# When loads and operand splits are issued in a filter-and-convolution stage ahead of a tiled linear layer

## The chip, the cores and the metric

One Trainium2 chip, one of its cores. The metric is the time of one execution in microseconds (us) on the device; lower is better. The engines are TensorE (PE in the profile, its weight loads PEld), VectorE (DVE), ScalarE (ACT), GpSimd (POOL) and SyncE (SP), which here only issues transfers. Sixteen DMA engines carry all transfers.

## The reference

Two layers with residuals, on x of shape (128, 32, 512) in float32. The first builds one filter of 512 taps for each of 32 heads, and convolves each head's rows with it, causally, with a skip term and a mask by length:

```
K = 2 * Re(sum_n Ct[h, n] * exp(dtA[h, n] * l))        # l = 0..511, 64 terms a head
y = causal_conv(x, K) + x * D;  y = y * (l < length);  x = x + y
```

The second is a linear layer 512 to 512 with a low-rank addition picked by each batch row's adapter number (32 adapters, rank 16):

```
x = x + x @ W.T + bias + (x @ A[id].T) @ B[id].T
```

## The kernel before, in words

Everything is float32. TensorE takes it as two parts in its own rounded format (a high part, and the remainder), so each operand is split: ACT copies to the rounded type, then DVE or POOL subtracts.

**Filters.** The heads come in five groups (GROUPS: heads 0-3, 4-7, 8-15, 16-23, 24-31). For a group DVE runs six steps (turns, phases, whole, fraction, multiply, scale; lines 652 to 683) and ACT a sine; TensorE multiplies (group, line 863) into 16 x 32 taps a head; ACT and DVE split the result (lines 446 to 465, 635 to 640), and ACT stores it to a padded tensor in HBM, k_pad. STEPS_AT says in which head's turn DVE does the steps of groups 3 and 4. K_AFTER says after which head of the convolution TensorE does the product of groups 2, 3 and 4; ACT stores it four heads later in its own order, which is when that head has ended.

**Convolution.** For each head SP loads a strip (line 246): 128 overlapping pieces of 4 KB of k_pad, so that the filter stands as a Toeplitz block. Six strip buffers; strip h waits until head h-6 has been multiplied, and at the first head of a group until that group's store has landed. x of two heads is one load of 512 KB (load_pair, line 221). ACT and DVE split x of a head (split_x, line 428; remainder, line 707) into one of four buffers, TensorE does 12 products for the head (head, line 875), and DVE masks the result into z_all.

**Tile stage.** Afterwards 32 tiles of 4 batch rows go through the linear layer. It needs W split (with the identity added), A split in SBUF, B split and stored to HBM as two tables of 512 rows (b_tab), from which POOL gathers 128 rows a tile. B is first loaded into the buffers that later take x_t tiles.

**What sets the order.** SP's list is one queue, written by hand as tables by head number. In the loop over heads (line 253) strip h is issued, and behind it what X_AT, A_AT, W_AT, TAB_HI_AT, TAB_LO_AT, BIAS_AT and XT_AT have for h; a store waits there for its table half. ACT's list is one loop too (line 486): the group's store, split_x(h), a sine, then SPLIT_B, SPLIT_A, SPLIT_W for h. POOL's is straight: remainders of B, of A, additions of the identity to W, remainders of W, then gathers.

Of the kernel before, what the change touches and what calls it, by code (L numbers as in the profile page):

```python
# [12 lines left out]
P = 128  # L13
# [49 lines left out]
XP = 2  # L63
# [8 lines left out]
X_AT = {1: 7, 3: 8, 6: 9, 8: 10, 10: 11, 14: 12, 16: 13, 19: 14, 21: 15}  # L72
A_AT, W_AT = {5: 0, 7: 1}, {11: 0, 13: 1}
TAB_HI_AT, TAB_LO_AT = {18: 0, 20: 1}, {22: 0, 23: 1}
BIAS_AT = 24
XT_AT = {25: 0, 26: 1, 27: 2, 28: 3}
SPLIT_B = {14: 0, 15: 1, 16: 2, 17: 3}
SPLIT_A = {18: 0, 19: 1, 20: 2, 21: 3}
SPLIT_W = {25: 0, 26: 1, 27: 2, 28: 3}
K_AFTER = {2: 1, 3: 7, 4: 13}  # L80
STEPS_AT = {3: (4, 5, 6, 7, 8, 9), 4: (10, 11, 12, 13, 14, 15)}
# [5 lines left out]
def build(nc, x_conv, x_tile, params, table, d_row, length, ids_all, w_t, bias, a_t, b_rows, row_of, out):  # L87
    ctx = ExitStack()
    with ctx:
# [83 lines left out]
        w_in = [sem(f"w_in{n}") for n in range(2)]  # L173
        a_in = [sem(f"a_in{n}") for n in range(2)]
        x_landed = [sem(f"x_landed{n}") for n in range(NH // XP)]
# [44 lines left out]
        def _(sp):  # L220
            def load_pair(n):
                sp.dma_start(z_all[:, n * XP:(n + 1) * XP, :, :].rearrange("p h c b -> p h (c b)"),
                             x_conv[:, n * XP:(n + 1) * XP, :]).then_inc(x_landed[n], 16)

            def load_half(to, src, n, done):
                c = to.shape[1] // 2
                sp.dma_start(to[:, n * c:(n + 1) * c, :], src[:, n * c:(n + 1) * c, :]).then_inc(done[n], 16)

            def store_half(e, n, part, done):
                rows = b_tab[e * AD * R:(e + 1) * AD * R, :].rearrange("(p n) l -> p n l", n=NW)  # L230
                sp.dma_start(rows[:, 2 * n:2 * n + 2, :], part[:, 2 * n:2 * n + 2, :].bitcast(F32)).then_inc(done, 16)
# [4 lines left out]
            load_pair(0)  # L236
            load_pair(1)
# [15 lines left out]
            for h in range(NH):  # L253
# [6 lines left out]
                if h in X_AT:  # L260
                    load_pair(X_AT[h])
# [3 lines left out]
                if h in A_AT:  # L265
                    load_half(a_raw, a_t, A_AT[h], a_in)
                if h in W_AT:
                    load_half(w_sb, w_t, W_AT[h], w_in)
# [39 lines left out]
        def _(pool):  # L308
# [79 lines left out]
            for c in range(LC):  # L388
                pool.wait_ge(w_in[c // 2], 16)
                d = w_sb[:, c, c * P:(c + 1) * P]  # L390
                g.tensor_tensor(d, d, eye[:, :], ALU.add).then_inc(w_eye, 1)
            pool.wait_ge(w_eye, LC)
            pool.wait_ge(tab_lo_stored, 32)
            for n in range(LC):
                split_w(n)
# [31 lines left out]
        def _(act):  # L427
            def split_x(h):

                act.wait_ge(x_landed[h // XP], 16)  # L430
# [35 lines left out]

            act.wait_ge(par_in, 16)
# [18 lines left out]
            for h in range(XS, NH):  # L486
# [12 lines left out]
                if h in SPLIT_A:  # L499
                    n = SPLIT_A[h]  # L500
                    part = slice(n * AD // NW, (n + 1) * AD // NW)
                    act.wait_ge(a_in[n // 2], 16)
# [502 lines left out]
```

## Time and profile before

| | |
|---|---|
| median of 3 runs | 223.64 us (223.31 to 224.23) |
| profiled execution | 224.23 us, span 222.5 us |
| PE busy | 196.1 us (88%) |
| PEld busy | 167.4 us (75%) |
| DVE busy | 172.7 us (78%) |
| ACT busy | 114.4 us (51%) |
| POOL busy | 90.8 us (41%) |
| DMA | 56.46 MB, mean 254 GB/s over the span |
| largest lines | PE L921 (tile stage) 85.1 + 50.3 us; PE L884 (convolution) 67.8 us |

The profile shows one execution. Busy times are sums over the span, and engines overlap, so they don't add up to it. A slice of the page is one fortieth of the span, 5.56 us. L884 is line 884 of the kernel.

### The profile page before, as it was taken

To read this page: it belongs to the slowest core of one execution; us is meant where nothing else is said; L and a number is where in the kernel's file an instruction comes from. 1 tells how busy PE (TensorE), PEld (TensorE's weight loads), DVE (VectorE), ACT (ScalarE), POOL (GpSimd) and SP (SyncE) were. 2 spreads that over 40 slices of the span, in tenths; PEclk is the share of its full clock that TensorE was granted. 3 is DMA by queue.
4 is the path that set the end of the run, shared out by engine and by line. 5 is a ranking of instruction groups with operands and counts; after the bars stand their busy time and mean duration, and the time that the engine had idled before them with its cause. 6 is when DMAs were issued, how large, how long until landed. Compare 5 with 4: busy or idle time off the path is not lost.

```text
span 222.5 us, 4340 instructions
## 1 busy us (share of the span) xinstructions
PE 196.1 (88%) x1046; PEld 167.4 (75%) x1046; DVE 172.7 (78%) x374; ACT 114.4 (51%) x329; POOL 90.8 (41%) x144
## 2 busy tenths in 40 slices
PE   0065799999899889989899999999999999999993
PEld 0043699988798779977688888888888888888882
DVE  4787649978799966668999888878888888887641
ACT  2738134336364343156766766666666666666310
POOL 4820000005297075408665455545454555454300
PEclk9997589999999999999999999999999999999998
DMA  5995999899999999714566776767676767663412
GB/s 134 309 379 147 354 417 384 266 403 411 409 404 408 416 391 409 256 46 144 180 225 248 214 245 183 242 192 217 208 228 189 230 197 233 192 217 108 175 49 94
DMA packets 21537, 56.46 MB, mean 254 GB/s; under 512 B 3410, under 2 KB 3858, under 8 KB 21394
## 3 DMA queue, kind: packets, MB, share of 16 engines
q1 hardware_dynamic: 18370, 47.78, 60.0%
q0 software_dynamic: 2560, 8.39, 12.5%
q10 hardware_dynamic: 592, 0.13, 0.3%
q8 instruction: 5, 0.08, 0.1%
q14 instruction: 10, 0.08, 0.1%
HBM read 45.64 MB, written 10.65 MB: 253 GB/s over the span
## 4 chain that ended last, share of the span: by engine, by line
PE 66%; DVE 15%; DMA 11%; issue 4%; ACT 3%; ACTq 1%; POOL 0%; DVEq 0%; SPq 0%; POOLq 0%
PE y_ps L921 37%; PE z_ps L884 15%; DMA strip<-k_pad 7%; PE z_ps L909 6%; PE y_ps L930 3%; PE y_ps L931 3%; DVE z_all L716 3%; DMA k_pad<-k_sb 2%; DVE xp L710 1%; ACT xp L433 1%; DVE ee L682 1%; DMA par<-params 1%; DVE gg L677 1%; PE k_ps L870 1%; DVE work L667 1%
## 5 line engine op out<-in xcount | busy, mean ns | idle before, releaser
L921 PE MATMUL y_ps<-w_hi,xp 128*128 128x512 f32 x256 | 85.1, 393 | 0.0
L884 PE MATMUL z_ps<-xp,strip 128*128 128x512 f32 (+3 forms) x384 | 67.8, 335 | 4.3 <-DMA strip<-k_pad 4.2
L884 PEld LDWEIGHTS z_ps<-xp,strip 128*128 128x128 f32 x384 | 62.0, 202 | 10.4 <-DMA strip<-k_pad 6.2
L921 PEld LDWEIGHTS y_ps<-w_hi,xp 128*128 128x128 f32 x256 | 48.1, 188 | 9.7
L921 PE MATMUL y_ps<-w_lo,xp 128*128 128x512 f32 x128 | 50.3, 393 | 0.0
L402 POOL CAST ag<-a_hl 128x128 fp32r x64 | 24.4, 383 | 50.3 <-PE z_ps L909 34.0
L407 POOL DMA_INDIRECT b_hl<-b_tab,b_idx x32 | 38.6, 1208 | 9.6 <-issue 9.1
L516 ACT ACTIVATE ag<-a_hl 128x64 fp32r x128 | 25.6, 249 | 19.7 <-issue 19.4
L433 ACT ACTIVATE xp<-z_all 128x512 fp32r<-128x512 f32 x32 | 19.8, 627 | 28.2 <-PE z_ps L884 25.7
L803 DVE TENSOR_TENSOR a_raw<-y_ps,bias_sb 128x512 f32<-128x512 f32 x32 | 22.0, 689 | 14.3 <-issue 7.2
L716 DVE TENSOR_TENSOR z_all<-z_ps,mask 128x512 f32<-128x512 f32 (+2 forms) x33 | 22.1, 670 | 10.9 <-PE z_ps L884 10.6
L710 DVE TENSOR_TENSOR xp<-z_all,xp 128x512 fp32r<-128x512 f32 x32 | 24.6, 770 | 5.0 <-ACT xp L433 4.7
L921 PEld LDWEIGHTS y_ps<-w_lo,xp 128*128 128x128 f32 x128 | 24.0, 188 | 4.5
L536 ACT ACTIVATE h_hi<-h_m 64x128 fp32r<-64x128 f32 x64 | 19.5, 305 | 8.2 <-DVE h_m L783 6.5
L380 POOL TENSOR_TENSOR w_lo<-x_t,w_hi 128x512 fp32r<-128x512 f32 x4 | 5.4, 1362 | 44.6 <-ACT w_hi L498 44.6
L524 ACT ACTIVATE xp<-x_t 128x512 fp32r<-128x512 f32 x31 | 19.6, 632 | 7.7 <-PE y_ps L921 5.4
L909 PEld LDWEIGHTS z_ps<-xp,ag 128*128 128x128 f32 x128 | 19.5, 188 | 4.3 <-DVE z_all L716 1.2
L769 DVE TENSOR_TENSOR x_t<-x_t,z_all 128x512 f32<-128x512 f32 x31 | 21.3, 689 | 0.2 <-DVE z_all L716 0.2
L909 PE MATMUL z_ps<-xp,ag 128*128 128x256 f32 x128 | 20.4, 281 | 1.1 <-DVE xp L819 1.1
L773 DVE TENSOR_TENSOR xp<-x_t,xp 128x512 fp32r<-128x512 f32 x31 | 21.0, 677 | 0.5 <-ACT xp L524 0.5
L870 PE MATMUL k_ps<-ee,gg 128*16 128x32 f32 x64 | 2.9, 199 | 16.3 <-DVE ee L682 16.3
L529 ACT ACTIVATE h_b<-z_ps 64x256 f32<-64x256 f32 x32 | 12.1, 377 | 8.9 <-PE z_ps L909 8.4
(107 smaller groups left out, 170.0 us busy)
## 6 DMA issues: line engine op xcount, KB each, us to landing
strip<-k_pad SPq DMA_DIRECT2D x32, 512.0 KB, 10.0
z_all<-x_conv SPq DMA_DIRECT2D x16, 512.0 KB, 10.6
x_t<-x_tile SPq DMA_DIRECT2D x32, 256.0 KB, 2.7
out<-a_raw SPq DMA_DIRECT2D x32, 256.0 KB
x_t<-b_rows SPq DMA_DIRECT2D x1, 1024.0 KB, 7.2
a_raw<-a_t SPq DMA_DIRECT2D x2, 512.0 KB, 9.2
w_sb<-w_t SPq DMA_DIRECT2D x2, 512.0 KB, 10.4
b_tab<-w_hi SPq DMA_DIRECT2D x2, 512.0 KB, 10.8
```

The source lines that it names most:

```text
L402: last = g.tensor_copy(ag[:, s, :, :, q, :].rearrange("p c e r -> p e c r"), src)
L407: g.indirect_dma_start(out=b_hl[:, t % BS, :].bitcast(F32), out_offset=None, in_=b_tab, in_offset=bass.IndirectOffsetOnAxis(ap=b_idx[:, t: ...
L433: act.activation(xp[:, h % XS, :, 0, :], z_all[:, h, :, :], ACT.Copy).then_inc(xc_hi_done, 1)
L516: last = act.activation(ag[:, s, :, e, q, :], src[:, e, :, :], ACT.Copy)
L710: V.tensor_tensor(xp[:, h % XS, :, 1, :], z_all[:, h, :, :], xp[:, h % XS, :, 0, :].bitcast(F32), ALU.subtract).then_inc(xc_lo_done, 1)
L716: V.tensor_tensor(z_all[:, h, :, b0:b1], in_chunks(z_ps[:, h % ZS, :])[:, :, b0:b1], mask[:, :, b0:b1], ALU.mult).then_inc(z_masked, 1)
L769: V.tensor_tensor(xt, xt, z_rows(t), ALU.add).then_inc(x1_done, 1)
L773: V.tensor_tensor(xp[:, s % XS, :, 1, :], in_chunks(x_t[:, s % XT, :]), xp[:, s % XS, :, 0, :].bitcast(F32), ALU.subtract).then_inc(xlo_do ...
L803: V.tensor_tensor(o_sb[:, (s - 1) % OS, :], y_ps[:, (s - 1) % TS, :], bias_sb[:, :], ALU.add).then_inc(o_done, 1)
L884: last = nc.tensor.matmul(z_ps[:, h % ZS, m * P:L], strip[:, h % SS, m * P:(m + 1) * P, t], xp[:, h % XS, 0:LC - m, e, :], start=(n == 0), ...
L909: last = nc.tensor.matmul(h_ps[:, s % TS, 0:2 * P], ag[:, s % TS, c, :, :, :].rearrange("p e b r -> p (e b r)"), xp[:, s % XS, c, :, :].re ...
L921: last = nc.tensor.matmul(y_ps[:, s % TS, :], xp[:, s % XS, c, e, :], w[:, c, :], start=(n == 0), stop=False)
```

## The change

It rewrites the hand-made order of the convolution stage.
- x from head 14 on is loaded in single heads of 256 KB (18 loads) instead of pairs (9 loads), at other head numbers. A and W are loaded in quarters instead of halves. The first two pairs are issued by ACT as its first instructions instead of by SP.
- The splits of B, A and W on ACT (and so the remainders on POOL) come at other heads. POOL's remainders of W come one block behind the additions of the identity instead of after all of them.
- The table stores are issued at other heads, and rows of B lie in another order, so that a store writes single rows of 2 KB instead of two adjacent ones.
- The products of filter groups 2, 3, 4 follow heads 0, 9, 16 instead of 1, 7, 13, and DVE's steps move with them.

The same bytes are moved and the same arithmetic is done.

```diff
--- before.py
+++ after.py
@@ -69,16 +69,18 @@
 EARLY = NH - 2
 NW = 4
 PRE = 7
-X_AT = {1: 7, 3: 8, 6: 9, 8: 10, 10: 11, 14: 12, 16: 13, 19: 14, 21: 15}
-A_AT, W_AT = {5: 0, 7: 1}, {11: 0, 13: 1}
-TAB_HI_AT, TAB_LO_AT = {18: 0, 20: 1}, {22: 0, 23: 1}
+X_AT = {1: 14, 2: 15, 4: 16, 5: 17, 6: 18, 8: 19, 10: 20, 11: 21, 13: 22, 15: 23, 16: 24, 18: 25, 19: 26, 21: 27,
+        22: 28, 23: 29, 24: 30, 25: 31}
+A_AT = {3: 0, 5: 1, 7: 2, 9: 3}
+TAB_HI_AT, TAB_LO_AT = {12: 0, 14: 1}, {17: 0, 20: 1}
+W_AT = {18: 0, 19: 1, 21: 2, 22: 3}
 BIAS_AT = 24
-XT_AT = {25: 0, 26: 1, 27: 2, 28: 3}
-SPLIT_B = {14: 0, 15: 1, 16: 2, 17: 3}
-SPLIT_A = {18: 0, 19: 1, 20: 2, 21: 3}
-SPLIT_W = {25: 0, 26: 1, 27: 2, 28: 3}
-K_AFTER = {2: 1, 3: 7, 4: 13}
-STEPS_AT = {3: (4, 5, 6, 7, 8, 9), 4: (10, 11, 12, 13, 14, 15)}
+XT_AT = {26: 0, 27: 1, 28: 2, 29: 3}
+SPLIT_B = {5: 0, 6: 1, 7: 2, 8: 3}
+SPLIT_A = {9: 0, 11: 1, 13: 2, 15: 3}
+SPLIT_W = {22: 0, 23: 1, 24: 2, 25: 3}
+K_AFTER = {2: 0, 3: 9, 4: 16}
+STEPS_AT = {3: (5, 6, 7, 8, 9, 10), 4: (12, 13, 14, 15, 16, 17)}
 QA = 2
 BC = AD * R // NW
 assert BC == P and G * (NA + NL) == L and NW == LC == XT and EARLY % XS == TS
@@ -170,9 +172,10 @@
 
         par_in, table_in, d_in, len_in, ids_in = (sem(n) for n in ("par_in", "table_in", "d_in", "len_in", "ids_in"))
         b_in, bias_in, row_in = (sem(n) for n in ("b_in", "bias_in", "row_in"))
-        w_in = [sem(f"w_in{n}") for n in range(2)]
-        a_in = [sem(f"a_in{n}") for n in range(2)]
-        x_landed = [sem(f"x_landed{n}") for n in range(NH // XP)]
+        w_in = [sem(f"w_in{n}") for n in range(NW)]
+        a_in = [sem(f"a_in{n}") for n in range(NW)]
+        pair_landed = [sem(f"pair_landed{n}") for n in range(PRE)]
+        x_landed = {h: sem(f"x_landed{h}") for h in range(XP * PRE, NH)}
         strip_landed = [sem(f"strip_landed{s}") for s in range(SS)]
         xt_landed = [sem(f"xt_landed{s}") for s in range(XT)]
         b_landed = [sem(f"b_landed{s}") for s in range(BS)]
@@ -220,21 +223,24 @@
         def _(sp):
             def load_pair(n):
                 sp.dma_start(z_all[:, n * XP:(n + 1) * XP, :, :].rearrange("p h c b -> p h (c b)"),
-                             x_conv[:, n * XP:(n + 1) * XP, :]).then_inc(x_landed[n], 16)
-
-            def load_half(to, src, n, done):
-                c = to.shape[1] // 2
+                             x_conv[:, n * XP:(n + 1) * XP, :]).then_inc(pair_landed[n], 16)
+
+            def load_x(h):
+                sp.dma_start(z_all[:, h, :, :].rearrange("p c b -> p (c b)"), x_conv[:, h, :]
+                             ).then_inc(x_landed[h], 16)
+
+            def load_part(to, src, n, done):
+                c = to.shape[1] // NW
                 sp.dma_start(to[:, n * c:(n + 1) * c, :], src[:, n * c:(n + 1) * c, :]).then_inc(done[n], 16)
 
             def store_half(e, n, part, done):
-                rows = b_tab[e * AD * R:(e + 1) * AD * R, :].rearrange("(p n) l -> p n l", n=NW)
-                sp.dma_start(rows[:, 2 * n:2 * n + 2, :], part[:, 2 * n:2 * n + 2, :].bitcast(F32)).then_inc(done, 16)
+                r = (NW * e + 2 * n) * P
+                sp.dma_start(b_tab[r:r + 2 * P, :].rearrange("(n p) l -> p n l", p=P),
+                             part[:, 2 * n:2 * n + 2, :].bitcast(F32)).then_inc(done, 16)
 
             sp.dma_start(par[:, :, :], params).then_inc(par_in, 16)
             sp.dma_start(tab[:, :], table).then_inc(table_in, 16)
             sp.dma_start(d_sb[:, :], d_row).then_inc(d_in, 16)
-            load_pair(0)
-            load_pair(1)
             sp.wait_ge(zeroed, 1)
             sp.dma_start(k_pad[:, 0:P, :].rearrange("h (o p) e -> h o (p e)", o=2),
                          zero[0:NH, :].unsqueeze(1).to_broadcast((NH, 2, P))).then_inc(pad_stored, 16)
@@ -258,14 +264,14 @@
                     sp.wait_ge(conv_done, h + 1 - SS)
                 load_strip(h, h % SS)
                 if h in X_AT:
-                    load_pair(X_AT[h])
+                    load_x(X_AT[h])
                 if h == 10:
                     sp.dma_start(ids[:, :], ids_all).then_inc(ids_in, 16)
                     sp.dma_start(row_c[:, :], row_of).then_inc(row_in, 16)
                 if h in A_AT:
-                    load_half(a_raw, a_t, A_AT[h], a_in)
+                    load_part(a_raw, a_t, A_AT[h], a_in)
                 if h in W_AT:
-                    load_half(w_sb, w_t, W_AT[h], w_in)
+                    load_part(w_sb, w_t, W_AT[h], w_in)
                 if h in TAB_HI_AT:
                     sp.wait_ge(tab_hi, 2 * TAB_HI_AT[h] + 2)
                     store_half(0, TAB_HI_AT[h], w_hi, tab_hi_stored)
@@ -386,13 +392,15 @@
                 g.tensor_tensor(a_hl[:, part, 1, :], a_raw[:, part, :], a_hl[:, part, 0, :].bitcast(F32),
                                 ALU.subtract).then_inc(a_split, 1)
             for c in range(LC):
-                pool.wait_ge(w_in[c // 2], 16)
+                pool.wait_ge(w_in[c], 16)
                 d = w_sb[:, c, c * P:(c + 1) * P]
                 g.tensor_tensor(d, d, eye[:, :], ALU.add).then_inc(w_eye, 1)
-            pool.wait_ge(w_eye, LC)
-            pool.wait_ge(tab_lo_stored, 32)
-            for n in range(LC):
-                split_w(n)
+                pool.wait_ge(w_eye, c + 1)
+                if c == 0:
+                    pool.wait_ge(tab_lo_stored, 32)
+                if c:
+                    split_w(c - 1)
+            split_w(LC - 1)
 
             def gather(t, s):
 
@@ -427,7 +435,7 @@
         def _(act):
             def split_x(h):
 
-                act.wait_ge(x_landed[h // XP], 16)
+                act.wait_ge(pair_landed[h // XP] if h // XP < PRE else x_landed[h], 16)
                 if h >= XS:
                     act.wait_ge(conv_done, h + 1 - XS)
                 act.activation(xp[:, h % XS, :, 0, :], z_all[:, h, :, :], ACT.Copy).then_inc(xc_hi_done, 1)
@@ -464,6 +472,9 @@
                               k_sb[:, s, 0:n, :, :].rearrange("a h c e -> a h (c e)")
                               ).then_inc(k_stored, 16)
 
+            for n in range(2):
+                act.dma_start(z_all[:, n * XP:(n + 1) * XP, :, :].rearrange("p h c b -> p h (c b)"),
+                              x_conv[:, n * XP:(n + 1) * XP, :]).then_inc(pair_landed[n], 16)
             act.wait_ge(par_in, 16)
             act.activation(ea[:, :], par[:, 0, :], ACT.Exp).then_inc(ea_ready, 1)
             act.wait_ge(zr_ready, 1)
@@ -499,7 +510,7 @@
                 if h in SPLIT_A:
                     n = SPLIT_A[h]
                     part = slice(n * AD // NW, (n + 1) * AD // NW)
-                    act.wait_ge(a_in[n // 2], 16)
+                    act.wait_ge(a_in[n], 16)
                     act.activation(a_hl[:, part, 0, :], a_raw[:, part, :], ACT.Copy).then_inc(a_hi_done, 1)
                 if h in SPLIT_W:
                     n = SPLIT_W[h]
@@ -991,7 +1002,7 @@
         "w_t": g["L1_cond_base_weight"].T.reshape(LC, P, L).transpose(1, 0, 2),
         "bias": g["L1_cond_base_bias"].reshape(1, L),
         "a_t": g["L1_cond_lora_A_w"].reshape(AD, R, LC, P).transpose(3, 0, 2, 1).reshape(P, AD, LC * R),
-        "b_rows": g["L1_cond_lora_B_w"].transpose(0, 2, 1).reshape(P, NW, L),
+        "b_rows": g["L1_cond_lora_B_w"].transpose(0, 2, 1).reshape(NW, P, L).transpose(1, 0, 2),
         "row_of": (AD * R * (np.arange(P) // BR) + np.arange(P) % R).astype(np.float32).reshape(P, 1),
     }
     arrays = {k: np.ascontiguousarray(v) for k, v in arrays.items()}
```

## Rows read from the trace of the kernel before

**Rows 1.** The page: GB/s moved by the DMA engines, 40 slices.
```profile
GB/s 134 309 379 147 354 417 384 266 403 411 409 404 408 416 391 409 256 46 144 180 225 248 214 245 183 242 192 217 208 228 189 230 197 233 192 217 108 175 49 94
```

**Rows 2.** Chain of waits: start us, us, what.
```profile
0.81 1.96 DMA par<-params
...
14.54 4.83 DMA k_pad<-k_sb
19.45 4.15 DMA strip<-k_pad
23.65 6.86 PE z_ps L884 x24
...
53.16 1.28 DVE gg L677
...
70.49 12.51 DMA strip<-k_pad
83.05 13.96 PE z_ps L884 x84
```

**Rows 3.** Timeline of TensorE: start us, us, instruction.
```profile
31.14 11.74 PE L884 MATMUL z_ps<-xp,strip 128*128 128x512 f32 x72
```

**Rows 4.** Windows: stretch, busy time of each engine, clock, DMA share, GB/s.
```profile
18.00:20.00 2.00, 1.22 (x13) 1.01 (x14) 1.38 (x5) 1.82 (x5) 0.00 (x0) 0.90 0.13 49
...
32.00:34.00 2.00, 2.00 (x14) 1.89 (x13) 0.85 (x4) 1.34 (x3) 0.00 (x0) 1.00 1.03 410
...
38.00:40.00 2.00, 2.00 (x15) 1.89 (x14) 1.38 (x3) 1.72 (x3) 0.00 (x0) 1.00 0.51 197
40.00:42.00 2.00, 2.00 (x14) 1.89 (x13) 1.93 (x6) 0.63 (x1) 0.00 (x0) 1.00 1.02 270
42.00:44.00 2.00, 2.00 (x28) 1.81 (x27) 2.00 (x4) 0.37 (x1) 0.00 (x0) 1.00 0.97 311
```

**Rows 5.** Line 227, the load of A issued at 30.9.
```profile
DMA to landing us min/median/max: 10.2/10.2/10.2
```

**Rows 6.** Line 250, strip 8, issued at 38.4.
```profile
DMA to landing us min/median/max: 4.5/4.5/4.5
```

**Rows 7.** Line 278, the first x_t tile, issued at 70.9.
```profile
DMA to landing us min/median/max: 12.8/12.8/12.8
```

**Rows 8.** DMA issues: tensors, queue, count, KB each, median us to landing.
```profile
x_t<-x_tile SPq DMA_DIRECT2D x32, 256.0 KB, 2.7
...
b_tab<-w_lo SPq DMA_DIRECT2D x2, 512.0 KB, 12.0
```

**Rows 9.** Timeline around the product of filter group 2.
```profile
24.95 0.42 DVE L682 TENSOR_TENSOR ee<-work,mag 128x256 f32<-128x256 f32 x1
...
30.44 0.64 PE L870 MATMUL k_ps<-ee,gg 128*16 128x32 f32 x16
...
32.14 0.31 ACTq L463 DMA_DIRECT2D k_pad<-k_sb  x1
```

**Rows 10.** Line 463, the five filter stores.
```profile
DMA to landing us min/median/max: 4.8/5.9/6.3
```

**Rows 11.** Timeline of POOL: its first gather.
```profile
88.31 1.36 POOL L407 DMA_INDIRECT b_hl<-b_tab,b_idx  x1 [0.51 <-issue]
```

**Rows 12.** Timeline of the start.
```profile
0.81 1.28 ACT L468 ACT_TABLE_LOAD   x1 [0.65 <-PEq L998]
...
1.26 0.42 SPq L234 DMA_DIRECT2D tab<-table  x1
2.11 0.82 SPq L222 DMA_DIRECT2D z_all<-x_conv  x2
...
3.49 0.47 POOL L334 TENSOR_SCALAR par<-par,tab 128x64 f32<-128x64 f32 x1 [1.62 <-DMA tab<-table]
...
10.02 0.51 DVE L628 TENSOR_TENSOR cs<-cs,ez 128x64 f32<-128x64 f32 x1 [0.74 <-POOL ez L356]
```

**Rows 13.** Line 222, the x pairs issued at 6.0 and 6.5.
```profile
DMA to landing us min/median/max: 12.0/12.4/12.9
```

## The prediction

> **What bounds the kernel now.** I read the page's rates in 40 slices first, then the chain of waits, then windows over the convolution, then single lines. A "unit" below is one 512 KB transfer. The whole change lies ahead of 98 us; from there TensorE runs the tile stage without a gap, and nothing in it changes. So the question is when the convolution ends. TensorE starts it at 23.65 and ends it at 97.0, 73.35 us [rows 2]. Its own work is less. Seven heads took 13.96 us behind the last stall, 1.96 each when the 0.2 us tail is taken off, and six heads and a bit in [rows 3] say the same (72 matmuls, 11.74): 32 x 1.96 = 62.7. The first 24 matmuls took 6.86 where 3.9 would do at the full clock [rows 2]: 2.9 more. Three groups of filter products between heads cost 0.7 each: 2.1. Sum 67.7. The other 5.6 us are stalls on strips. What sets them is the load queue: from the ninth to the sixteenth slice (44.5 to 89 us) the DMA engines move 391 to 416 GB/s without a break [rows 1], 1.29 us a unit, and a strip issued at 70.49 lands 12.51 us later [rows 2], where one with nothing ahead takes 4.15 to 4.5 [rows 2, 6]. A queue served in order adds that wait by itself, whoever issued the strip early or late. From strip 0's landing (23.6) to strip 25's (83.0), 25 strips and 17.66 units of other loads and stores were served (9 x pairs, 2 of A, 2 of W, 4 table stores, half a unit of bias, 0.16 of ids): 42.66 units in 59.4 us, 1.39 each.
>
> So conv time is bytes ahead of a strip, times the rate, plus what the queue stood idle. The diff keeps the bytes and moves them.
>
> **Bytes ahead of the late strips.** Other loads ahead of strip 8 are 5 units before and 4 after, and the difference stays 0.5 to 1.5 up to strip 25: 17.66 before; after, 17 half loads of x (8.5), 2, 2, 4, 0.5, 0.16 = 17.16. Half a unit less, 0.64 us earlier. Ahead of strip 29 the difference is still half a unit (both add two units in between), ahead of strip 31 nothing. Since strips 25 to 29 came just in time, the end follows strip 29: **-0.6**.
>
> **A gap in the queue goes.** SP may not load strip 8 before filter group 2 is stored; it waited until 38.45. The last load ahead (half of A, issued 30.9, 10.2 to land) landed at 41.1, strip 8 (4.5 to land) at 42.9: 1.8 us apart instead of 1.29 [rows 5, 6]. In windows: 197, 270 and 311 GB/s between 38 and 44, against 410 [rows 4]. By the landings it cost 0.5 at strip 8 and some 0.35 at the next load; by the windows 2.2 us. K_AFTER moves group 2 from behind head 1 to behind head 0. Its factors were ready at 25.4, head 0 ended at about 27.1, the product ran at 30.44, the store went out at 32.14 [rows 9]. It now goes out 3 us sooner, lands at about 35, and more than a strip is still queued then. I take the landings, as they are what a strip waits for: **-0.9** (bounds -0.9 and -2.2).
>
> **Groups 3 and 4 are put later** (behind head 9 for 7, 16 for 13). Strip 16 and strip 24 need their stores. From the end of head 9: 2.3 us to the issue (as 30.44 to 32.14, plus ACT's turn), 4.8 to 6.3 to land [rows 10], so strip 16 is issued about 8.2 us later, its slot having come free 5.5 us before. At that time the queue still holds strip 15 and half an x behind a wait of some 8 us; an unqueued strip takes 4.2. Both come out within half a microsecond of each other: **0**, bound +1.4. For group 4 the queue is longer: 0. If TensorE waits less for group 4's factors than before (gg took 1.28 then [rows 2]), that pays nothing as long as the strips pace it.
>
> **Half loads.** Eighteen single heads, four quarters each of A and W take 2 KB a partition instead of 4, and the table stores write single 2 KB rows. In the full queue a 256 KB load landed 0.68 us behind a strip (issue 70.86, 12.8 to land; strip 70.49, 12.51) [rows 2, 7] against 0.645 for half a unit. 34 halves x 0.035: **+1.1**, bounds 0 and +1.3. Loads issued alone show another price: 256 KB in 2.7 us [rows 8], so 2 us of it are not bytes. The Trainium skill (DMA: Bandwidth & Descriptors, section Bandwidth, Measured) asks for transfers of 1 MiB or more for 75% of peak, and puts about 2 us of fixed time on each; by it 34 halves would be paid for dearly. The 0.68 us between two landings in the full queue doesn't agree.
>
> **Table and W work earlier on POOL.** ACT's splits of W move from heads 25 to 28 to heads 22 to 25, so POOL reaches its first two gathers three heads (5.9 us) before the 88.31 of [rows 11]. They move half a unit each. Before, they met strips 29 to 31; now they are wholly ahead of strip 29. +0.8 (0 to +1.3). POOL now waits for the low table store ahead of the second W block, and ACT behind it; what queues there is split_x(24), whose head starts at about 79 (83.05 less two heads). The store is issued at about 60 and takes 12.0 [rows 8], so it lands at 72, and 5 us are left. B's and A's splits move to heads 5 to 15, beside other steps of DVE. DVE's operations stretch beside POOL's (gg of group 4 took 1.28 while POOL split B [rows 2]), but x parts are made three heads, 5.9 us, ahead of their use: 0, bound +1.
>
> **The start.** ACT issues x pairs 0 and 1 ahead of its table load. Three effects. (a) ACT's two issues take about 0.45 each, so its 1.28 us table load ends at 3.0 for 2.1, and Exp starts 0.15 later; its user on POOL stands behind three operations that begin at 3.49 [rows 12], so 0. (b) SP's remaining loads go out 0.87 sooner, and the pairs 1.3 sooner than 2.11. The first store of the filter was issued at 14.54 and landed at 19.37, when the last x pair landed too (6.46 + 12.9) [rows 2, 13]. With the queue drained 1.2 us sooner, it lands up to 1.1 sooner. (c) par and tab, issued at 0.81 and 1.26, landed after 2 us each [rows 2, 12]. Now two units of x run beside them, 2.6 us of transfer. POOL is the chain from tab on: it waits for tab until 3.49, works on to ez, for which DVE waits until 10.02 [rows 12]. A late tab delays everything by as much, 0 to 2.6. With a middle of 1.4 the store goes out at 15.9 and lands at 18.8, still before 19.37: **-0.5** (-1.1 to +2.6).
>
> The row of (c) has a rule behind it: the Trainium skill (DMA: Bandwidth & Descriptors, Queues, rings and completion order) says that each DMA engine takes turns between the rows that have work, a packet at a time, so x packets would come between those of par and tab. By it alone the late end of (c) is the likelier. That rule is a rival below.
>
> **Sum.** -0.6 -0.9 +0 +1.1 +0.8 -0.5 = -0.1 us; from the profiled 224.23 (span 222.5) to 224.1. That execution is 0.6 above the median of the three runs, so against 223.64 I say 223.5. A difference under 0.5%, 1.1 us, can't be told from none here. Its own range, from the bounds of the middle terms: 222.4 to 224.8.
>
> **Rivals.**
> Start contention (slower). x packets hold back tab by nearly 2.6 us, and the filter store still takes its 4.83 us from issue, because that is its own price and not the queue's. Then strip 0 and all behind it come 1.5 to 2.6 late: 225.5 to 226.6. For it: POOL has no slack from tab on. Against: the store landed just when the queue ran dry (49 GB/s between 18 and 20 us [rows 4]). It decides once tab is more than about 1.4 us late. 20%.
> The even order gives queue time back (faster). A unit cost 1.39 us where 1.29 is the rate of the slices; 42.66 x 0.1 = 4.3 us is idle and unevenness, of which I credit 0.9 only. If half of the rest goes too, and the start gives its 1.1: 223.5 - 1.7 - 0.6 = 221.2; TensorE's own 67.7 is 5.6 below, so it wouldn't stop that. For it: strips no longer stand behind 4 units at once, and the queue never ends. Against: the slices from 44 us on show hardly any idle time. 25%.
> The later groups don't hide. Strip 16 or 24 lands a head late and the queue stands empty 1.5 to 3 us: 225 to 226.5. Against: the queue is over 6 us long at both. 10%.
> My forecast, 45%: of it 0.12 under 222.5 and 0.03 over 224.8.
>
> **Chances.** Faster 0.12 + 0.25 = 0.37; slower 0.20 + 0.07 + 0.03 = 0.30; same 0.33. The range reaches over most of both sides: 220.9 to 225.9.
>
> **What would show it.** Convolution start: the first z_ps product within 22.5 to 24.3, and tab landing after 3.3. Gap: no window under 380 GB/s between 24 and 85. Group 2's store issued at 28 to 30. A strip's landing time in the middle of the stage shorter (7 to 10 us), and again near 11 in the last ten heads. TensorE still waits for strips between heads 19 and 29; if it doesn't, and DMA falls under 390 GB/s, my bound was wrong. If the start is 1.5 us late, the first rival holds.

## The result, and the profile after

The changed kernel takes **229.68 us** (median of 4 runs, 229.26 to 230.96); the kernel before took 223.68 beside it (4 runs, 223.31 to 224.23). The ratio is 1.0275, 95% interval 1.0228 to 1.0323: slower by 6.0 us. I had said 223.5, within 220.9 to 225.9, so the prediction was wrong. The profiled execution took 228.59 (span 226.9), 4.4 us more than that of before (224.23, span 222.5). Traces can explain these 4.4; the other 1.6 us lie between the profiled execution and the timed ones, and no trace shows them. The ratios leave out executions that count as slow, among them those over 1.5% above the kernel's fastest: one of four with the pairs back on SP and four of twelve with the new places alone.

The page of the changed kernel: the clock that TensorE was granted and the rate (GB/s), in 40 slices.

```profile
PEclk9999999988999999999999999999999999999999
...
GB/s 202 313 354 161 358 287 392 345 409 389 162 404 374 391 405 402 393 43 92 146 274 239 229 209 225 203 237 185 234 185 231 199 218 211 211 222 108 175 48 92
```

In [rows 1] the rate stood at 391 to 416 from the ninth slice to the sixteenth. Now the eleventh (56.7 to 62.4 us) has 162: the load queue ran dry in the middle of the convolution. At 409 GB/s the missing bytes of that slice would be 3.4 us.

The chain of waits (start, us, what), where [rows 2] had strips and 6.86 us of products:

```profile
1.26 4.35 DMA tab<-table
...
43.27 1.52 DVE work L686
...
44.81 1.27 DVE gg L688
...
51.92 5.53 DMA k_pad<-k_sb
...
57.46 4.86 DMA strip<-k_pad
...
83.75 11.52 DMA strip<-k_pad
95.31 6.09 PE z_ps L895 x36
```

Three things are new. The chain begins with tab, 4.35 us. It runs through two steps of group 3's factors on DVE (work, gg). And strip 16 hangs on the store of group 3, issued at 51.92. The convolution ends at 101.4 where it ended at 97.0: the same 4.4 us as between the spans. The tile stage behind it is unchanged.

The window view around the empty stretch (stretch; busy time of PE, PEld, DVE, ACT, POOL; clock; DMA share; GB/s):

```profile
56.00:58.00 2.00, 2.00 (x15) 1.88 (x14) 1.97 (x4) 0.00 (x0) 0.00 (x0) 1.00 0.38 140
58.00:60.00 2.00, 2.00 (x15) 1.88 (x14) 1.39 (x3) 1.18 (x3) 0.00 (x0) 1.00 0.81 195
60.00:62.00 2.00, 2.00 (x14) 1.88 (x13) 1.47 (x2) 1.54 (x3) 1.30 (x1) 1.00 0.91 161
...
43.00:93.00 50.00, 43.87 (x277) 39.87 (x276) 38.47 (x65) 18.51 (x33) 16.22 (x18) 0.97 0.99 367
```

It is the pattern of strip 8 in [rows 4] (197, 270, 311), eight strips later and deeper. TensorE is busy all through the hole: it works off strips that it has. It waits only 0.20 us for strip 16 itself, and then 0.76 and 1.50 us for strips 19 and 20. Part of the reason is that it had already lost time at 48 to 52 us: behind its wait for group 3's factors it was granted 0.62 of the clock, and 72 products took 13.47 us, where [rows 3] had 11.74.

```profile
48.00:52.00 4.00, 4.00 (x30) 3.64 (x31) 3.81 (x7) 0.82 (x2) 0.00 (x0) 0.62 1.04 411
```

Over 43 to 93 us the mean is 367 GB/s; the same view of before has 396.

TensorE's own account of the convolution, the line of the page of after and that of before (busy us, mean ns | waits for strips):

```profile
L895 PE MATMUL z_ps<-xp,strip 128*128 128x512 f32 (+3 forms) x384 | 67.0, 333 | 5.2 <-DMA strip<-k_pad 5.2
...
L884 PE MATMUL z_ps<-xp,strip 128*128 128x512 f32 (+3 forms) x384 | 67.8, 335 | 4.3 <-DMA strip<-k_pad 4.2
...
57.79 0.64 PE L870 MATMUL k_ps<-ee,gg 128*16 128x32 f32 x16 [0.98 <-DVE ee L682]
```

Of the 4.2 us of before, 1.7 lie ahead of the first head. So behind the first head the waits for strips grew from 2.5 to 5.2 us, and the waits for factors from 0.98 (last line, group 4 in the kernel before) to 2.67 (1.10 and 1.57, shown further down). The first head began 0.8 us later, and the products themselves took 0.8 less (at the lower clock, the kernel before lost 2.9 us in its first heads, and this one 1.7 at 48 to 52 us). Together that is 0.8 + 2.7 + 1.7 - 0.8 = 4.4 us, the difference of the two traces.

### The profile page after: what moved, and what is told of

The parts are those of the page before. It is cut to its first block, busy times and chain, and to the rows that moved or that the text cites. A ratio compares the mean times of both kernels' runs of the same rounds, so it can differ in the third digit from the quotient of the medians.

```text
span 226.9 us, 4356 instructions
## 1 busy us (share of the span) xinstructions
PE 195.8 (86%) x1046; PEld 167.3 (74%) x1046; DVE 172.3 (76%) x374; ACT 114.0 (50%) x329; POOL 89.8 (40%) x144
## 4 chain that ended last, share of the span: by engine, by line
PE 62%; DMA 17%; DVE 10%; ACT 3%; issue 3%; POOL 2%; ACTq 0%; SPq 0%; POOLq 0%; DVEq 0%
PE y_ps L932 37%; DMA strip<-k_pad 13%; PE z_ps L895 12%; PE z_ps L920 6%; PE y_ps L941 3%; PE y_ps L942 3%; DMA k_pad<-k_sb 2%; DMA tab<-table 2%; DVE xp L721 1%; DVE z_all L727 1%; PE k_ps L881 1%; DVE work L686 1%; DVE gg L688 1%; ACT mag L446 1%; DVE x_t L780 1%
## 5 line engine op out<-in xcount | busy, mean ns | idle before, releaser
L895 PE MATMUL z_ps<-xp,strip 128*128 128x512 f32 (+3 forms) x384 | 67.0, 333 | 5.2 <-DMA strip<-k_pad 5.2
L410 POOL CAST ag<-a_hl 128x128 fp32r x64 | 24.0, 377 | 56.7 <-PE z_ps L920 42.5
L881 PEld LDWEIGHTS k_ps<-ee,gg 128*16 128x16 f32 x64 | 2.5, 104 | 21.2 <-issue 15.2
```

What stands on the lines that cost most here:

```text
L410: last = g.tensor_copy(ag[:, s, :, :, q, :].rearrange("p c e r -> p e c r"), src)
L895: last = nc.tensor.matmul(z_ps[:, h % ZS, m * P:L], strip[:, h % SS, m * P:(m + 1) * P, t], xp[:, h % XS, 0:LC - m, e, :], start=(n == 0), ...
```

## The experiments

Fourteen kernels. None leaves out or changes any of the computation; they differ in place and time alone. Each ratio is against the kernel before, timed beside it on the same chip, with its 95% interval.

### Each part by itself, put into the kernel before

**The start alone.**
```
 # SP
-load_pair(0)
-load_pair(1)
 # ACT, ahead of its wait for par
+for n in range(2): act.dma_start(<x pair n>).then_inc(x_landed[n], 16)
```


> The kernel before with one part of the change alone: ACT issues x pairs 0 and 1 as its first instructions. tab should land near 5.6 (3.3 before) and the first filter store go out at 16.8 (14.5). Queue theory: the store still lands about 1 us sooner, strip 4 about 1 us later; 223.2 to 224.7. Start theory: the 2.2 us are passed on, 225.5 to 226.5.

Measured 1.0052 [1.0012, 1.0093], 224.01 us: a small loss, 1.2 us by the ratio. Its timelines of POOL and TensorE (start, us, instruction, idle time before it and what ended it):
```profile
5.66 0.46 POOL L332 TENSOR_SCALAR par<-par,tab 128x64 f32<-128x64 f32 x1 [3.79 <-DMA tab<-table]
...
23.34 5.03 PE L885 MATMUL z_ps<-xp,strip 128*128 128x512 f32 x24
```
POOL starts at 5.66, where it started at 3.49 [rows 12]; the late tab comes from the start alone. TensorE nevertheless starts its heads at 23.34, 0.3 sooner than in [rows 2], and the 24 products take 5.03 for 6.86, so this one profiled execution (222.93 us) was even quicker than that of before. The 5.03 is chance, as the last section shows: the clock at the first heads differs between kernels with one and the same start. One execution doesn't carry a difference of a microsecond; the ten executions together say slower. Its trace does show a gap ahead of strip 4, 291 and 258 GB/s between 28 and 32 us, where before moved 416 and 418. That this gap is the loss is likely and not shown.

**The filter groups alone.**
```
-K_AFTER = {2: 1, 3: 7, 4: 13}
-STEPS_AT = {3: (4, ..., 9), 4: (10, ..., 15)}
+K_AFTER = {2: 0, 3: 9, 4: 16}
+STEPS_AT = {3: (5, ..., 10), 4: (12, ..., 17)}
```


> The kernel before with one part of the change alone: K_AFTER and STEPS_AT as after the change. Queue theory: it costs what the queue stands idle ahead of strips 16 and 24, and saves the gap ahead of strip 8. Loads queue deeper here than in the changed kernel, so 0 to +1.5: 223.5 to 225.0. If late groups cost time by themselves, 226 or more.

Measured 1.0077 [1.0048, 1.0106], 225.23 us. The rival "the later groups don't hide" holds, for this part alone. TensorE's timeline, the chain, and two windows:
```profile
64.67 0.64 PE L870 MATMUL k_ps<-ee,gg 128*16 128x32 f32 x16 [2.58 <-DVE ee L682]
...
68.02 5.83 DMA k_pad<-k_sb
...
56.00:60.00 4.00, 3.69 (x24) 3.35 (x23) 2.86 (x3) 3.77 (x8) 3.27 (x3) 1.00 0.85 268
60.00:64.00 4.00, 2.10 (x14) 1.83 (x12) 3.93 (x5) 1.15 (x2) 4.00 (x3) 1.00 1.01 304
```
Both later groups cost. At strip 16 the rate falls to 268 and 304. At group 4 TensorE waits 2.58 us for the factors: their steps now stand behind heads 12 to 17, where POOL is busy without a break (4.00 of 4 us) on remainders of B and A, and DVE's work and gg take 1.52 and 1.27 us beside it, for 0.42 and 0.29 undisturbed. The group's store goes out at 68.02 only. Behind the wait the clock fell too (0.60 and 0.55 between 66 and 70 us): 48 products took 9.46 us, where four heads at 1.96 are 7.84. In the changed kernel POOL has only two remainders of A left in these heads (53.56 and 60.06), and the product of group 4 starts without a wait (64.48), so this cost of the part by itself isn't paid there.

**The 2 KB rows alone**: x pairs 7 to 15, A and W as two loads each in the old place, table stores with single 2 KB rows.
```
+for h in range(n * XP, (n + 1) * XP):
+    sp.dma_start(z_all[:, h, ...], x_conv[:, h, :])        # was one load of two heads
+for m in (2 * n, 2 * n + 1):
+    sp.dma_start(to[:, m * c:(m + 1) * c, :], src[...])    # c a quarter, was a half
+r = (NW * e + 2 * n) * P                                   # table rows "(n p)", were "(p n)"
```


> The kernel before with the transfers alone made small: x pairs 7 to 15, A and W each as two loads of 2 KB a partition, one behind the other at the old place, and the table stores writing single 2 KB rows. By the landings read before (0.68 against 0.645 us a half) +1.1: 224.6. If the half loads are the main rest of the loss (e3 stayed 3.4 above), 226 to 227.

Measured 0.9994 [0.9966, 1.0021], 223.58 us: no cost. In the list of DMA issues (count, KB each, median us to landing) the row `z_all` now has 18 loads of 256 KB among the 512 KB strips (32 of them, 10.0 us median):
```profile
z_all<-x_conv SPq DMA_DIRECT2D x18, 256.0 KB, 10.4
```

**The splits alone.**
```
-SPLIT_B = {14: 0, 15: 1, 16: 2, 17: 3}
-SPLIT_A = {18: 0, 19: 1, 20: 2, 21: 3}
+SPLIT_B = {5: 0, 6: 1, 7: 2, 8: 3}
+SPLIT_A = {9: 0, 11: 1, 13: 2, 15: 3}
```


> The kernel before with one part of the change alone: ACT splits B at heads 5 to 8 and A at 9, 11, 13, 15 (W as before). VectorE theory: POOL's remainders then stand beside the steps of groups 3 and 4, the factors come 2 to 3.5 us late as in e2 and e3, TensorE waits, SP frees its slots later and the queue runs dry: 225.0 to 227.0. Queue theory without that: 223.0 to 224.0.

Measured 1.0109 [1.0055, 1.0163], 225.96 us: the costliest part, and the one that I had at nothing. Its timeline at group 3's factors, and TensorE's:
```profile
39.15 3.00 POOL L380 TENSOR_TENSOR w_lo<-x_t,w_hi 128x512 fp32r<-128x512 f32 x2 [4.08 <-ACT w_hi L498]
...
40.91 1.51 DVE L675 TENSOR_TENSOR work<-work,ct 128x256 f32<-128x256 f32 x1
...
42.10 1.44 POOL L386 TENSOR_TENSOR a_hl<-a_raw,a_hl 128x512 fp32r<-128x512 f32 x1
...
42.46 1.23 DVE L677 TENSOR_TENSOR gg<-work 128x128 f32<-128x128 f32 x1
...
45.61 1.03 PE L870 MATMUL k_ps<-ee,gg 128*16 128x32 f32 x16 [3.67 <-DVE ee L682]
...
62.40 0.64 PE L870 MATMUL k_ps<-ee,gg 128*16 128x32 f32 x16 [1.96 <-DVE ee L682]
63.10 35.59 PE L884 MATMUL z_ps<-xp,strip 128*128 128x512 f32 x216
...
46.00:52.00 6.00, 6.00 (x35) 5.47 (x32) 4.78 (x9) 2.60 (x5) 1.28 (x1) 0.61 1.04 409
```
DVE's work and gg take 1.51 and 1.23 us beside POOL's remainders. TensorE waits 3.67 and 1.96 us for the factors of groups 3 and 4, then runs 18 heads (216 products) without a stall. The wait of 3.67 costs more than itself: behind it the granted clock was 0.61 between 46 and 52 us (last line), and 72 products took 13.72 us for 11.74 [rows 3]. So here the end is set by TensorE and its two waits and no longer by strips: the bound has changed. Two causes were left: POOL's remainders hold DVE, or ACT's high parts, in order among its other work, come late.

**POOL's remainders held back, ACT's high parts early.** The splits kernel with one wait more, ahead of POOL's remainders of B:
```
+pool.wait_ge(conv_done, 13)
```


> The kernel of e7 (splits of B at heads 5 to 8, of A at 9 to 15) with POOL alone held back: it waits for 13 finished heads before its first remainder of B. ACT does its copies where e7 has them. POOL theory (DVE's steps stretch beside POOL's remainders: 1.51 and 1.23 us for 0.43 and 0.29): TensorE's 3.7 us wait for group 3's factors goes to under 1; group 4's wait may stay or grow, as POOL now works beside its steps. Total 223.8 to 225.5. ACT theory (ACT's copies stand ahead of the x splits and the sine, so DVE gets its operands late): the 3.7 us wait for group 3 stays at 2.5 to 4; 225.5 to 226.5.

Measured 0.999 [0.9956, 1.0025], 223.07 us: the whole loss is gone, although ACT still does its high parts in heads 5 to 15. Its timelines of DVE and TensorE:
```profile
38.24 0.42 DVE L676 TENSOR_TENSOR work<-work,ct 128x256 f32<-128x256 f32 x1
...
38.70 0.29 DVE L678 TENSOR_TENSOR gg<-work 128x128 f32<-128x128 f32 x1
...
41.56 0.64 PE L871 MATMUL k_ps<-ee,gg 128*16 128x32 f32 x16
...
56.10 0.64 PE L871 MATMUL k_ps<-ee,gg 128*16 128x32 f32 x16
...
79.82 15.90 PE L885 MATMUL z_ps<-xp,strip 128*128 128x512 f32 x96 [0.34 <-DMA strip<-k_pad]
```
The same two operations take 0.42 and 0.29, both products start without a wait (no bracket behind them), and the last heads wait on a strip again. POOL's theory holds and ACT's falls; with the wait gone, the clock stays up as well (1.00 between 36 and 44 us).

**The new places alone**: after, with the start, the groups and the splits of B, A and W as before, and the table stores at their old heads. What stays are the small loads at their new heads.
```
-X_AT = {1: 7, 3: 8, 6: 9, ...}      # pairs
+X_AT = {1: 14, 2: 15, 4: 16, ...}   # single heads
-A_AT, W_AT = {5: 0, 7: 1}, {11: 0, 13: 1}
+A_AT, W_AT = {3: 0, 5: 1, 7: 2, 9: 3}, {18: 0, 19: 1, 21: 2, 22: 3}
-XT_AT = {25: 0, 26: 1, 27: 2, 28: 3}
+XT_AT = {26: 0, 27: 1, 28: 2, 29: 3}
```


> The changed kernel with the start, the groups and all splits and table stores put back: what is left of the change is the small loads at their new places. Sum theory (the parts add: 0.5 + 0.8 + 1.1% for start, groups and splits of 2.75): this part 0 to +0.4%, 223.4 to 224.6. Rival (the places of the loads carry a large share by themselves): 225.5 or more.

Measured 1.0034 [1.0001, 1.0068], at the edge of what can be told, and from eight executions (222.69 to 225.39 us). Four more took 226.50 to 226.92; the median of all twelve is 224.79, so with them the part would cost more. The four parts add up: 0.52 (start) + 0.77 (groups) + 1.09 (splits) + 0.34 (places, rows of 2 KB in it) = 2.72%, where the whole costs 2.75%. The closing of the sum is partly luck. The five intervals are 0.3 to 0.5 points wide to each side, so by an estimate from them the sum could be off by some 0.9 points, 2 us. And the parts don't cost in the same places alone and together: TensorE waits 2.58 us for group 4's factors with the groups alone and not at all in the changed kernel, 3.67 for group 3's with the splits alone and 1.57 in the changed kernel. The new heads of the table stores and of W's splits were taken alone by no kernel; what they cost stays open within those 2 us.

### Each part undone in the changed kernel

**Pairs 0 and 1 back on SP.**
```
 # SP
+load_pair(0)
+load_pair(1)
 # ACT
-for n in range(2): act.dma_start(<x pair n>)...
```


> The changed kernel with one part undone: SP issues x pairs 0 and 1 again, behind par, tab and d. Queue theory (the end follows the total idle time of the load queue): tab lands near 3.3 instead of 5.6, group 1's store about 2 us sooner, so the idle second ahead of strip 4 goes; but the first filter store lands at 19.4 again instead of 18.3. Net 0 to -2 us: 227.7 to 229.7 against 229.7. Start theory (the late start is passed on to the end): -2.2 or more, 227.5 or less, with the other parts left at about +3.8.

Measured 1.0209 [1.0091, 1.0327], 227.78 us (median of four; the ratio is from three).

**Groups and steps back.**
```
-K_AFTER = {2: 0, 3: 9, 4: 16}
+K_AFTER = {2: 1, 3: 7, 4: 13}
```
with STEPS_AT of before.

> The changed kernel with K_AFTER and STEPS_AT as before (group 2 behind head 1, 3 behind 7, 4 behind 13). Queue theory: the queue no longer stands empty ahead of strip 16 (3.9 us between two landings there where 1.29 is usual), so 2.6 us come back, less 0.9 for a gap ahead of strip 8: 227.0 to 228.0. Start theory: the groups hide behind queued strips; no change, 229.2 to 230.2.

Measured 1.0236 [1.0175, 1.0297], 228.03 us.

**Both back.** The two edits above together.

> The changed kernel with both parts undone (start on SP, K_AFTER and STEPS_AT as before). What is left is the half loads, their places and the splits' places. Queue theory: 1.1 us of longer service for half loads less 0.6 for fewer bytes ahead: 224.0 to 225.5. If the half loads cost much more than the 0.035 us each that was charged, it stays above 226.5.

Measured 1.0159 [1.0086, 1.0232], 226.83 us. Taking out the start gives 0.66 points back, the groups 0.39, both 1.16. What is left, 1.6%, is about splits and places by themselves (1.09 + 0.34). The expectation above would put it down to half loads that cost more than charged; the kernel of the 2 KB rows says no, and most of the rest is the splits. The intervals of the first two overlap that of the change itself, so alone they would prove little; the kernels of one part each agree with them.

### The gap at strip 8

**Group 2 behind head 0, nothing else.**
```
-K_AFTER = {2: 1, 3: 7, 4: 13}
+K_AFTER = {2: 0, 3: 7, 4: 13}
```


> The kernel before with the product of filter group 2 alone moved from behind head 1 to behind head 0. Queue theory: strip 8 and all behind it land sooner (in e5 strip 15 landed 2.1 us sooner), nothing is lost at groups 3 and 4; last strip 1 to 2 us sooner, 221.8 to 222.8. Rival (what is gained early is lost again, since the later strips are bound by their slots and by VectorE): 223.2 to 224.0.

Measured 0.9989 [0.9962, 1.0017], 222.88 us: not to be told from no change.

**The same edit on the new places.**
```
 # the kernel of the new places
-K_AFTER = {2: 1, 3: 7, 4: 13}
+K_AFTER = {2: 0, 3: 7, 4: 13}
```


> The kernel of e10, with group 2 behind head 0 as well. Queue theory: fewer bytes ahead of strips 8 to 24 and no gap ahead of strip 8: 221.0 to 222.8. Rival: no gain that lasts, 223.5 to 224.5.

Measured 0.998 [0.9952, 1.0008], 223.08 us. The loss of the places (0.34%) is gone with it, so the gap at strip 8 was probably where it came from: a queue with less in it at that time waits longer for group 2. The two intervals just meet, so this is likely and not shown.

**A loaded ahead of the first strip.** While the first filter store is on its way, nothing else runs (49 GB/s, [rows 4]).
```
-A_AT, W_AT = {5: 0, 7: 1}, {11: 0, 13: 1}
+A_AT, W_AT = {}, {11: 0, 13: 1}
 # ahead of the first strip
+for n in range(2): load_half(a_raw, a_t, n, a_in)
```


> The kernel before with both halves of A issued ahead of the first strip instead of behind strips 5 and 7. Queue theory: the queue is not empty while the first filter store is on its way (it stood nearly idle from 17.4 to 20.5), so the store lands about 1 us later but 2 units less stand ahead of the late strips; last strip 1.5 to 2.5 us sooner: 221.2 to 222.5. Start theory: the first strip comes later and the end with it, 224.7 to 226.5.

Measured 1.0048 [1.0014, 1.0082], 224.57 us: slower. The queue is then shorter at strip 8, by the two units that had covered group 2's store. A window there (before: 197 GB/s, [rows 4]):
```profile
38.00:40.00 2.00, 2.00 (x14) 1.88 (x13) 1.38 (x3) 1.60 (x3) 0.00 (x0) 1.00 0.24 72
```
The first head is 1.1 us late as well (24.77 for 23.65). The next kernel tells the two apart.

**Both.** The kernel above with K_AFTER {2: 0, 3: 7, 4: 13}.

> The kernel before with A ahead of the first strip (as e8, which was 1.0 slower, since the gap ahead of strip 8 stayed and ate the 2 units) and group 2 behind head 0. Queue theory: now strip 8 is issued 2 to 3 us sooner into a queue with 2 units less; last strip 1 to 2 us sooner, 221.8 to 223.2. Rival (a later first strip is passed on to the end): 224.3 to 225.0.

Measured 0.9964 [0.9929, 0.9999], 222.84 us, the quickest of all, and just clear of no change; one such edge among fourteen intervals is no proof of a gain. The first head is late here too, and the loss of the kernel above is gone, so that loss came in the main from the gap at strip 8. A window, and TensorE's first head and last stall:
```profile
18.00:20.00 2.00, 1.15 (x13) 0.93 (x14) 1.30 (x5) 1.85 (x5) 0.00 (x0) 0.94 0.71 279
...
24.56 3.78 PE L886 MATMUL z_ps<-xp,strip 128*128 128x512 f32 x12 [2.69 <-DMA strip<-k_pad]
...
82.17 13.94 PE L886 MATMUL z_ps<-xp,strip 128*128 128x512 f32 x84 [0.83 <-DMA strip<-k_pad]
```
The load goes through at 279 GB/s where 49 moved. It costs 0.9 us at the first head (24.56 for 23.65) and starts the last seven heads 0.9 us sooner (82.17 for 83.05, [rows 2]).

**Half of A in that place, with the new places and K_AFTER 2: 0.**
```
-A_AT = {3: 0, 5: 1, 7: 2, 9: 3}
+A_AT = {7: 2, 9: 3}
 # ahead of the first strip
+for n in range(2): load_part(a_raw, a_t, n, a_in)
```


> The kernel of e11 with two quarters of A, one unit, ahead of the first strip. Queue theory: the first filter store lands 0.3 to 0.6 us later, one unit less stands between strips 3 and 8; last strip 0.5 to 1 us sooner than e11: 222.0 to 223.0. Rival (the first strip's delay is passed on): 223.2 to 224.2.

Measured 0.9996 [0.9957, 1.0034], 223.39 us: no gain on top.

## Why the prediction was wrong, by its own steps

**What bounds the kernel.** The queue of loads, up to the end of the convolution. That was right of the kernel before in the main. But of the 5.6 us that the sum calls stalls on strips, TensorE's timeline has 2.5 us of waits for strips and 0.98 for group 4's factors (57.79, shown above); the wait for factors was there to be seen. The bound was taken as fixed, and it isn't: in the splits kernel the end hangs on TensorE and two waits for factors, and in the changed kernel on the chain factors, store, strip 16.

**Bytes ahead of the late strips, -0.6.** The ledger may well be right, but no kernel measured it by itself. The nearest pair, group 2 behind head 0 with and without the new places, gave 0.998 and 0.9989, which can't be told apart. The term prices a full queue, and the queue stood idle.

**The gap at strip 8, -0.9.** It was priced by landings, up to strip 8, and taken as paid out in full at the end. Alone it gave -0.1% [-0.38, +0.17]: -0.9 us, which is -0.40%, lies just outside that interval, and zero lies inside. **This step failed,** by its size, though the gap itself went as I had said. Windows of the changed kernel:
```profile
28.00:30.00 2.00, 2.00 (x25) 1.80 (x24) 0.84 (x2) 0.81 (x3) 0.00 (x0) 1.00 0.79 230
30.00:32.00 2.00, 2.00 (x15) 1.88 (x14) 1.34 (x3) 1.78 (x3) 0.00 (x0) 1.00 1.00 287
...
36.00:38.00 2.00, 2.00 (x15) 1.88 (x13) 1.97 (x5) 0.63 (x1) 1.43 (x1) 1.00 1.04 416
```
Group 2's store went out at 29.58, strip 8 was issued at 36.49, and the half x behind it landed 1.9 us after the last load ahead of it, which is one and a half units at 1.29. But another gap opened ahead of strip 4, which I had not looked for: with the start late, group 1's store went out at 22.47 for 20.0, strip 4 was issued at 27.54 for 25.64, and the rate fell to 230 and 287 GB/s, where I had said that no window would be under 380.

**Groups 3 and 4 later, 0. This step failed.** Bound +1.4, measured +0.77% or 1.7 us. Timelines of the changed kernel, TensorE's and DVE's last step of the group:
```profile
47.99 0.64 PE L881 MATMUL k_ps<-ee,gg 128*16 128x32 f32 x16 [1.57 <-DVE ee L693]
...
51.44 0.40 DVE L650 TENSOR_TENSOR k_sb<-k_ps,k_hi 16x256 f32<-16x256 f32 x1
```
I charged 2.3 us from the end of head 9 to the store's issue. Head 9 ended at 46.4. TensorE waited 1.57 for the factors, and from the product to the issue it took 3.9 (47.99 to 51.92), because DVE's low part (51.44) stands in order behind its work for the heads. That is 5.5 us for 2.3, and this 3.2 is the margin that I had "within half a microsecond". The landing (5.53) was inside my 4.8 to 6.3. Strip 16 landed at 62.3, 3.9 us behind the load ahead of it, where the queue delivers a unit every 1.29: 2.6 us lost. For group 4 I argued that a wait of TensorE for factors pays nothing as long as strips pace it. The 2.58 us wait of the groups kernel also delays the store, and through it strip 24, and the clock falls behind it. A filter group has two users, the product and the strips behind its store, and I priced one.

**Half loads, +1.1. This step failed,** by its size: 0.9994 [0.9966, 1.0021], so 0 within 0.8 us. I read a toll of 0.035 us per half from a single pair of landings (0.68 for 0.645) and multiplied it by 34. That difference was below what one landing can tell. It also hid the other misses in the sum.

**Table and W work earlier on POOL, +0.8; "beside other steps of DVE: 0". The second half failed, and it was the largest miss:** +1.09% or 2.4 us against a bound of +1. I had seen the cause in the trace of before (gg of group 4 took 1.28 while POOL split B, [rows 2]) and asked only whether x parts would be late. They weren't; the factors of groups 3 and 4 were, which DVE makes in the same heads. The changed kernel shows the same:
```profile
42.75 3.17 POOL L392 TENSOR_TENSOR a_hl<-a_raw,a_hl 128x512 fp32r<-128x512 f32 x2
```
It runs beside the work and gg of 1.52 and 1.27 us in the chain above. Of the first half: the gathers came 1.9 us sooner (86.43 for 88.31) and not 5.9, as POOL waited 5.97 us for the low table store. What the heads of the table stores and of W's splits cost was measured by no kernel, so whether the +0.8 came stays open.

What decides is where the operands lie. DVE's work and gg, with both inputs in SBUF, went from 0.42 to 1.51 and from 0.29 to 1.23 in the splits kernel. The masking of a head, with one input in PSUM, doesn't stretch even when it runs wholly beside a remainder of POOL, and a TENSOR_SCALAR with its one tensor input in SBUF does (0.22 in the kernel before). From the changed kernel:
```profile
34.03 1.30 POOL L386 TENSOR_TENSOR w_lo<-x_t,w_hi 128x512 fp32r<-128x512 f32 x1 [0.32 <-ACT w_hi L509]
34.16 0.69 DVE L727 TENSOR_TENSOR z_all<-z_ps,mask 128x512 f32<-128x512 f32 x1
...
53.56 1.30 POOL L392 TENSOR_TENSOR a_hl<-a_raw,a_hl 128x512 fp32r<-128x512 f32 x1 [7.64 <-ACT a_hl L514]
53.60 1.34 DVE L668 TENSOR_SCALAR work<-work 128x128 f32<-128x128 f32 x1
```
The Trainium skill (SBUF — State Buffer, section SBUF: two separate sides) says that GpSimd and VectorE, in a two-port mode or in its forms with two SBUF inputs beside a GpSimd operation that reads SBUF, take one shared pair of ports, each locking out the other for a whole instruction. The trace agrees: in the splits kernel work was issued at 40.91 and ended at 42.42, just behind the remainder that ended at 42.1, and gg, issued at 42.46, ended at 43.69 behind one that ended at 43.54; the operation with a PSUM input had no stretch.

**The start, -0.5. This step failed, with the wrong sign:** +0.52% or 1.2 us. The changed kernel's timeline, the store's time to landing, and TensorE:
```profile
0.81 0.90 ACTq L476 DMA_DIRECT2D z_all<-x_conv  x2
...
5.83 0.45 POOL L340 TENSOR_SCALAR par<-par,tab 128x64 f32<-128x64 f32 x1 [3.96 <-DMA tab<-table]
...
DMA to landing us min/median/max: 1.5/1.5/1.5
...
21.03 0.61 PE L881 MATMUL k_ps<-ee,gg 128*16 128x32 f32 x8 [2.16 <-DVE ee L693]
...
21.71 2.93 PE L872 MATMUL y_ps<-xp 128*128 128x512 f32 x6
24.43 2.34 PE L895 MATMUL z_ps<-xp,strip 128*128 128x512 f32 x12
...
27.88 0.64 PE L881 MATMUL k_ps<-ee,gg 128*16 128x32 f32 x16 [1.10 <-DVE ee L693]
```
Tab takes 4.35 us, POOL starts 2.3 us late, and the first filter store goes out at 16.79 for 14.54. I had put 1.4 in the middle of 0 to 2.6, and 2.3 came. The rival of start contention has that half right. Its other half is wrong: the store then needed 1.5 us for 4.83, so 4.83 was the queue's price, and it landed at 18.3, 1.1 us sooner than before. My step ended there. But the late factors also move everything else made of them: group 1's product to 21.03, behind it six products that only keep the clock up, until 24.4. Strip 0 had landed at 22.35 and waited for TensorE, and the first head began 0.8 us later than before. The same delay runs through group 1's store into the gap ahead of strip 4.

The Trainium skill (DMA: Bandwidth & Descriptors, section Queues, rings and completion order) says that a DMA engine takes turns, a packet at a time, between the rows that have work. The trace agrees: with two units of x on the other row, tab took 4.35 us for 2.0, and par 3.7 us for 1.96 [rows 2].

**The sum.** -0.1 was said and +6.0 measured (+4.4 between the profiled executions). What the parts cost alone: start 1.2, groups 1.7, splits 2.4, places 0.8. The parts cost in other places together than alone, so that they add up to 6.1 is partly luck; by the traces the 4.4 us are 0.8 at the first head, 1.7 of waits for factors and 2.7 of waits for strips, less 0.8 of quicker products. Three of the parts I had as rivals or bounds. The rivals got one chance each, as if only one could come; they came together, because all of them push the same chain, factors to store to strip, and it has no slack at either end.

## What to carry to other kernels

When a resource is full on the average, look for what refills it: here eight strips hang on one filter store, so the slack of each store's chain decides, counted from the factors to the landing and with every place in order on the engines between. Ahead of moving work onto an engine that looks idle, list what its neighbour does in the same stretch with both inputs in SBUF, and who waits for just that. Small losses that hit one chain can come together; give their sum a chance as well. And price a wait of TensorE with what the clock takes behind it: here 2 us for a wait of 3.7.

## What the runs showed of the hardware that I had not expected

- The store of the first filter group took 1.5 us with little in the queues and 4.83 behind x loads that another engine had issued: most of its time was other bytes.
- POOL's subtraction of 128x512 makes a DVE operation of 0.29 to 0.43 us take 1.2 to 1.5, three to four times as long, when both its inputs are in SBUF, and a TENSOR_SCALAR of 0.22 us take 1.34; with one input in PSUM nothing is to be seen (0.69).
- 256 KB loads with 2 KB a partition cost nothing that could be told in a full queue (0.9994), though x_t loads of the same size in the tile stage need 2.7 us each [rows 8].
- Behind a wait of TensorE for factors the granted clock fell, and the products that followed took longer: after 3.67 us (splits kernel) 72 of them 13.72 us, after 2.58 (groups kernel) 48 of them 9.46, after 1.57 (changed kernel) 72 of them 13.47, where 72 took 11.74 and 48 would take 7.84. After 1.96 us (splits kernel) there was hardly a loss: 216 in 35.59, where 18 heads at 1.96 are 35.3.
- The granted clock at the first heads was not set by the change. Before, TensorE had the lower level (0.50, 1.2 GHz) from 20 to 28 us, and 24 products took 6.86 us [rows 2]; with the start alone they took 5.03. But two kernels that have the instructions of before up to the end of the first head, the groups alone and group 2 alone behind head 0, differ as much from each other:
```profile
23.19 2.17 PE L884 MATMUL z_ps<-xp,strip 128*128 128x512 f32 x12 [0.98 <-DMA strip<-k_pad]
...
23.46 3.78 PE L884 MATMUL z_ps<-xp,strip 128*128 128x512 f32 x12 [1.03 <-DMA strip<-k_pad]
```
What the level there was worth at the end can't be said, as strips pace the heads behind it either way.
